# A graph layer's edge steps: waiting for gathers by quad in place of by section

### Which function is being tuned?

```python
# 212,500 edges, sorted by destination
xn   = layernorm(x)
msgs = xn[src] * edge_weight[:, None]
agg  = segment_sum(msgs, dst, num_segments=12500)
x    = x + agg @ W.T + b
H    = gelu(layernorm(x) @ W1 + b1)
probs = softmax(H @ Wg + bg)          # 8 experts
# every node takes the expert of its largest probability, e:
x    = x + probs[:, e] * (H @ Wd[e] + bd[e])
```

### Which lines change?

The three semaphores of the ring's sections become twelve, one for each quad of a section. GpSimd waits before each quad in place of each half of a section. TensorE waits for a quad's gathers just before that quad's first product, and runs the second product of the same quad right behind the first. VectorE's `accumulate` of a quad now stands ahead of the next quad's copy.

```diff
-        s_gath = [sem(f"gathered{h}") for h in range(SECTIONS)]
+        s_gath = [[sem(f"gathered{h}_{q}") for q in range(QUADS)] for h in range(SECTIONS)]
...
                 for j in range(STEP_TILES):
-                    if j % (STEP_TILES // 2) == 0:
-                        pool.wait_ge(s_edge_mm, g * STEP_TILES + STEP_TILES // 2 + j)
+                    if j % QUAD == 0:
+                        pool.wait_ge(s_edge_mm, g * STEP_TILES + QUAD + j)
                     nc.gpsimd.indirect_dma_start(
...
-                    ).then_inc(s_gath[h], 16)
+                    ).then_inc(s_gath[h][j // QUAD], 16)
...
             def gather_step(g, h):
 
-                pe.wait_ge(s_gath[h], (g + (SECTIONS - h)) * STEP_TILES * 16 // SECTIONS)
...
                     def partial(q):
 
+                        pe.wait_ge(s_gath[h][q], (g + (SECTIONS - h)) * QUAD * 16 // SECTIONS)
                         pe.wait_ge(s_narrow, g * 2 + q // 2 + 1)
...
-                    partial(0)
-                    for q in range(1, QUADS):
+
+                    for q in range(QUADS):
                         partial(q)
-                        place_quad(q - 1)
-                    place_quad(QUADS - 1)
+                        place_quad(q)
                 with pe.If(wide == 1):
+                    for q in range(QUADS):
+                        pe.wait_ge(s_gath[h][q], (g + (SECTIONS - h)) * QUAD * 16 // SECTIONS)
...
                     copy_parts(0)
                     narrow_onehots(g + 1, start, 0)
+                    accumulate(0)
                     copy_parts(1)
                     narrow_weights(g + 1, start, 0)
-                    accumulate(0)
+                    accumulate(1)
                     copy_parts(2)
                     narrow_onehots(g + 1, start, 1)
-                    accumulate(1)
+                    accumulate(2)
                     copy_parts(3)
                     narrow_weights(g + 1, start, 1)
-                    accumulate(2)
                     accumulate(3)
```

### What does the profiler show before the change?

One profiled execution on the slowest core, in us unless ns is written; L12 is line 12 of the kernel. 1 busy time (PEld: TensorE's weight loads), 2 busy tenths in 40 slices (PEclk: granted clock), 3 DMA queues, 4 the chain that ended last, 5 costly groups with the idle time before them and its releaser, 6 DMA issues.

```text
span 3609.1 us, 40719 instructions
## 1 busy us (share of the span) xinstructions
PE 2045.6 (57%) x10526; PEld 1310.9 (36%) x10527; DVE 1150.8 (32%) x3507; ACT 443.6 (12%) x847; POOL 1825.5 (51%) x1988
## 2 busy tenths in 40 slices
PE   0134555455545555455545644555355557699998
PEld 0122232233323332233223322333133324588887
DVE  8222332233323332233223322333133324633332
ACT  5000000000000000000000000000000001033343
POOL 1666545655465545655565555555645440155554
PEclk9995666566656666566656655666566668799999
DMA  9333332333333332333233323333333321455554
GB/s 363 89 87 98 107 102 85 114 105 104 100 92 108 106 101 83 115 105 103 83 117 105 105 81 111 106 106 108 93 100 105 103 70 72 162 182 179 180 182 141
DMA packets 153598, 420.31 MB, mean 116 GB/s; under 512 B 33320, under 2 KB 67499, under 8 KB 150880
## 3 DMA queue, kind: packets, MB, share of 16 engines
q0 software_dynamic: 100032, 300.27, 28.3%
q1 hardware_dynamic: 53536, 119.73, 8.9%
HBM read 328.02 MB, written 92.82 MB: 117 GB/s over the span
## 4 chain that ended last, share of the span: by engine, by line
PE 43%; another core or an unknown queue 23%; issue 19%; DVEq 7%; DVE 5%; DMA 1%; ACT 1%; POOL 1%; SPq 0%; ACTq 0%; POOLq 0%
PE psE L507 10%; PE psH L557 10%; DVEq L301 3%; PE psG L499 3%; PE psA L638 3%; PE psG L638 2%; PE psE L638 2%; PE psH L638 2%; PE psR L499 2%; PE psA L578 2%; DVEq L295 2%; DVE rows L942 1%; PE psG L564 1%; DVE parts L853 1%
## 5 line engine op out<-in xcount | busy, mean ns | idle before, releaser
L387 POOL DMA_INDIRECT big<-xn_table,src_i x1664 | 1593.1, 957 | 1351.6 <-PE psG L499 559.9
L507 PE MATMUL psE<-place,parts 128*128 128x64 f32 x1664 | 440.8, 431 | 991.7 <-DVE parts L853 752.3
L507 PEld LDWEIGHTS psE<-place,parts 128*128 128x128 f32 x1664 | 378.7, 324 | 1251.4 <-DVE parts L853 850.9
L557 PE MATMUL psH<-xn2T,w 128*128 128x512 f32 x800 | 425.6, 689 | 103.5 <-issue 66.5
L450 ACT ACTIVATE hidT<-psH,b 128x512 f32<-128x512 f32 x200 | 136.4, 687 | 2376.4 <-issue 1287.0
L499 PE MATMUL psR<-big,sel_narrow 128*32 128x256 f32 x1664 | 216.5, 612 | 283.1 <-issue 283.1
L557 PEld LDWEIGHTS psH<-xn2T,w 128*128 128x128 f32 x800 | 173.3, 223 | 326.6 <-issue 272.4
L860 DVE TENSOR_TENSOR big<-psE,big 128x128 f32 x416 | 121.3, 291 | 434.0 <-PE psE L507 214.6
L853 DVE COPY parts<-psR 128x256 f32<-128x256 f32 x208 | 87.9, 423 | 496.9 <-remote 433.7
L499 PE MATMUL psG<-big,sel_narrow 128*32 128x256 f32 x1664 | 217.6, 614 | 0.0
L864 DVE TENSOR_TENSOR place<-iota,shift_f 128x256 f32<-128x256 f32 x104 | 44.8, 431 | 447.8 <-issue 447.8
(11 more groups left out here) (194 smaller groups left out, 2238.9 us busy)
## 6 DMA issues: line engine op xcount, KB each, us to landing
row_table<-rows SPq DMA_DIRECT2D x25, 2064.0 KB
big<-xn_table,src_i POOLq DMA_INDIRECT x1664
big<-in_x SPq DMA_DIRECT2D x10, 1280.0 KB, 17.4
xn_table<-big SPq DMA_DIRECT2D x10, 1280.0 KB, 13.0
big<-in_x SPq DMA_DIRECT2D x25, 512.0 KB
row_table<-big SPq DMA_DIRECT2D x25, 512.0 KB, 3.0
big<-in_Wd SPq DMA_DIRECT2D x8, 1024.0 KB, 12.0
hidT<-in_dstT SPq DMA_DIRECT2D x2, 840.0 KB, 30.4
```

The lines of the kernel that those rows point to most:

```text
L387: nc.gpsimd.indirect_dma_start(out=xring[:, h * STEP_TILES + j, :], out_offset=None, in_=xn_dram[:, :], in_offset=bass.IndirectOffsetOnAxi ...
L507: mm = nc.tensor.matmul(psE[q % 2][:, k * NARROW:(k + 1) * NARROW], parts[:, q % 2, k * P:(k + 1) * P], place[:, q, :], start=True, stop=True)
L557: mm = nc.tensor.matmul(psH[c % 2][:, :], w1[:, k, c * P:(c + 1) * P], xn2T[:, k, :], start=(k == 0), stop=(k == KC - 1))
```

### What were the times without the change?

| what | before |
|---|---|
| median of three runs | 3603.67 us (3602.17 to 3612.21) |
| profiled execution | 3611.05 us |
| span of its trace | 3609.1 us |
| TensorE products busy | 2045.6 us, 57% |
| VectorE busy | 1150.8 us, 32% |
| GpSimd busy | 1825.5 us, 51% |
| gathers by GpSimd | 1664 |

### Faster or slower?

The edit cost 5.7% of the run time.

The changed kernel takes 3801.23 us (median of 9 runs, 3788.95 to 3806.21); the kernel before took 3596.83 us in the 10 runs measured beside it. The ratio is 1.0567, with a 95% interval of 1.0545 to 1.0589: slower by 204 us.

The account below looks back on a forecast made before the run. A ring of three gather sections passed between GpSimd and TensorE with VectorE sets a step of about 23 us. Serial order adds 80 us (exposed steps) to 340 us (all), taken as about 120 us: 3725 us, range 3440 to 3850.

Parts of the forecast that it names:

- The quad: On TensorE and VectorE: first product, copy, placing product and two handovers in serial order make 2.75 us a quad, 11 us a step.
- The step: From a step's first copy on: about 9.9 us in place of 6.6, 3.3 us more; 340 us over all 104 steps.
- What the gathers hide: GpSimd's 20 us a section hide the serial order except in 25 or so steps next to node steps, 80 us; 120 taken.
- The finer waits: In the ring: GpSimd goes on after the first quad, some 0.4 us earlier; TensorE's waiting by quads should free little.
- The rival: Unknown queue (23% of wait chain) is gathers landing; quads remove GpSimd's 3.13 us pause in 104 steps, near 3280 us; faster 0.28.

### Why was the prediction right in direction and short in size?

The kernel was forecast at 3725 us and measured at 3801.23 us, slower as forecast and inside the range of 3440 to 3850 us. Of the loss of 204 us, 120 us were foreseen: the order's price, a little short. The price of the finer waits was left out.

The main cause of the outcome is the serial order of each quad on TensorE and VectorE: product, copy and placing product one after the other. With that order alone put into the kernel before, it took 3736.36 us in place of 3599.01 us, 3.8% more (interval 3.5 to 4.2%). The finer waits are the lesser cause: with them and the old order the kernel took 3679.79 us.

- The quad: 2.75 us were worked out from 1.08, 0.42 and 1.11 us and two handovers; the copies in the changed kernel follow each other by 2.67 us. Right.
- The step: 3.3 us more a step were expected where nothing hides them, 340 us for 104 steps. With gathers made for the first three sections only, the kernels of the two orders, each with its own waits, differ by 330 us (one run each). Right.
- What the gathers hide: about 120 us were taken to remain, between 340 us and the 80 us of the steps next to node steps, since GpSimd's 20 us a section hide the rest. The order alone costs 137 us. Near enough, though it was a choice between two bounds and not a sum, so the nearness is in part luck. That the price is paid next to node steps is borne out: away from them GpSimd's sections follow each other by 22.9 us with either order, and 103 of the 137 us are in its 23 pauses next to node steps, 28.41 us each in place of 23.93. A path that the prediction doesn't have lengthens them: GpSimd waits for half a section, and the second quad's first product, which frees it, now stands behind the first quad's placing product. In the step behind a node step GpSimd goes on 3.28 us after the start of VectorE's `place` mask, VectorE's first work of a step, where it went on 3.06 us before it (means of 23 node steps). In the kernel before, a step already stood still while TensorE's results were held back: 3.98 us from the last copy to the last addition, against 2.06 us without gathers. With the new order alone that stretch is 1.92 us; part of the longer chain takes the place of the wait (means over 103 steps).
- The finer waits: the step that failed. The prediction let GpSimd go on 0.4 us earlier and set no price on it. With all the finer waits and the old order the kernel took 3679.79 us, 81 us more (2.2%, interval 1.8 to 2.6%), and GpSimd's finer waits alone cost the same 2.2% (interval 1.8 to 2.7%), measured beside the kernel before on another chip. Away from node steps going on earlier wins nothing, as the sections still follow each other by 22.9 us. Next to a node step GpSimd pauses 27.46 us in place of 23.93, which over its 23 pauses is all 81 us: where it last goes on ahead of a node step, 13.11 us of the running step are left to its last addition, in place of 8.95 us (means of 23). With those 81 us the sum would have been 3806 us; that this is so near is in part luck, as the two parts measured alone make 218 us and not 204.
- The rival, that the unknown queue is the gathers' landing: it falls. Right after a pause of 32.10 us of GpSimd, with all three sections issued before it, the second step's copy still waited 4.98 us, till 2.2 us after GpSimd's new gathers had been issued. Freeing quads as their gathers land frees nothing there, as the data are in place; with TensorE's waits by quad alone the kernel got 1.0% slower, not faster.

Why more of the step is left when GpSimd goes on is shown in part. With GpSimd's finer waits alone, traced on that other chip, the time from the last copy of a step to its last addition was 7.31 us, against 3.98 us in the kernel before, while the time from the first copy to the last was 6.63 us, against 7.49 us. GpSimd's new gathers start earlier against the step that freed them, and its last results are held. But with TensorE's four waits alone and GpSimd's as before, the same two stretches were 5.59 and 6.66 us. So an earlier restart of GpSimd is not the only thing that moves the wait to the end of a step, and no run moved the restart by itself with all waits kept. Why TensorE's four waits alone cost 1.0% (interval 0.6 to 1.3%) stays open.

### What carries over to other kernels?

Before waits are made finer, show that what they wait for is late: here the rows had been in the ring for two sections, and the wait that looked like their landing ended when the stream of later gathers did. Letting a producer go on earlier can cost time: GpSimd's finer waits alone made the kernel 2.2% slower, and with all the finer waits its sections came no sooner, while the longer rest of the step was paid at the next node step. So take time from the consumer's last result, not from the producer's start. And keep the next quad's product ahead of the second product of the quad before it: that overlap was worth 3.06 us a step by itself (9.85 against 6.79 us without gathers).

### What did the runs show of the hardware?

While GpSimd's indirect gathers run, results of TensorE can reach other engines late, also where they have nothing to do with the gathered rows. Not all do: in the step right behind a node step the product recorded from 1043.60 us for 1.08 us was copied at 1044.75 us, with gathers issued every 1.25 us. The timeline of the changed kernel at the start of a node step (start, busy us, engine, line, [idle and releaser]):

```profile
997.15 3.33 PE L558 MATMUL psH<-xn2T,w 128*128 128x512 f32 x5
...
999.33 0.94 POOL L387 DMA_INDIRECT big<-xn_table,src_i  x1 [0.30 <-issue]
...
1003.10 1.27 ACT L450 ACTIVATE hidT<-psH,b 128x512 f32<-128x512 f32 x2 [92.50 <-remote]
...
1003.84 3.78 PE L558 MATMUL psH<-xn2T,w 128*128 128x512 f32 x4 [3.36 <-ACT hidT L450]
```

The hidden products of the first two blocks are recorded up to 1000.48 us (997.15 + 3.33). ScalarE, which waits for them, takes up the first only at 1003.10 us, 2.83 us after the end of the last gather's issue (999.33 + 0.94), and the second right behind it. TensorE then has idled 3.36 us for ScalarE. In three of the long waits the held result comes soon after the last packet of the gathers has ended: for ScalarE here the packet ended at 1001.68 us, 1.42 us before; for VectorE's copy at 1056.58 us of the changed kernel at 1055.81 us, 0.77 us before; for its copy at 1025.39 us of the kernel before at 1024.09 us, 1.30 us before. The copy at 1066.77 us of the changed kernel, of a product recorded from 1063.45 us for 1.08 us, came while gathers were still being issued. With gathers for three sections only, the mean wait of VectorE's first copy in a step fell from 3.59 to 0.01 us, and the old order's kernel took 2699.17 us in place of 3599.01 us; GpSimd's 20 us of gather issue a section fall away in that too, and TensorE's mean granted clock rose from 0.709 to 0.772, so the 900 us are not all the price of held results.

Whether TensorE's products themselves run late, or only the word of them, the trace doesn't tell: starts are recorded, ends are modelled. The Trainium skill, "Perfetto Trace Analysis", section "Tensor Engine Instruction (MATMUL, LD_WEIGHTS)", says that the profiler estimates a product's end and that the semaphore update follows only once PSUM has acknowledged the writes; the trace agrees that the recorded end isn't when others see it (a product recorded from 1049.53 us for 1.08 us, its copy at 1056.58 us). The Trainium skill, "SBUF — State Buffer", section "SBUF: two separate sides", says that a DMA and an engine's access to SBUF use separate ports and can't slow each other; if so, the gathers' writes to SBUF don't hold TensorE's accesses there, and no run here shows which path holds the results.
